# Feed-forward attention: score matmuls in pairs on two row halves, maxima on one row half, weighted values in two query halves

### What does this kernel compute?

```python
q = (x @ qw + qb).reshape(B, S, 16, 8).transpose(0, 2, 1, 3)
k = (x @ kw + kb).reshape(B, S, 4, 8).transpose(0, 2, 1, 3)
v = (x @ vw + vb).reshape(B, S, 4, 8).transpose(0, 2, 1, 3)
k = jnp.repeat(k, 4, axis=1)
v = jnp.repeat(v, 4, axis=1)
scores = jnp.einsum('bhqd,bhkd->bhqk', q, k) / np.sqrt(8)
attn = jax.nn.softmax(scores, axis=-1)
out = jnp.einsum('bhqk,bhkd->bhqd', attn, v)
...
src = rmsnorm(x + out @ ow + ob)
h = gelu(einsum('ecd,edf->ecf', padded_x, w1))   # 8 experts, 256 wide
src = src + weighted(einsum('ecf,efd->ecd', h, w2))
```

### What does the change do?

The operands of the even heads of a pair are held on rows 0 to 49, those of the odd heads on rows 64 to 113 (48 rows of products and 2 of the shift); the zeroed copy is gone. The two score matmuls of a pair follow each other on the two row halves, into two banks. A matmul for a maximum uses the 48 rows of one half: 16 in a row on the first half, then 16 on the second. The weighted values of a step are issued in two halves of 256 queries, the second after the second pair. All maxima run in the attention now, none in the experts. Operand loads of a unit go from 12 to 18 transfers, shift loads from 2 to 4. The pause in the list of small pieces is 4 steps, not 12.

```diff
-        q_op = fsb("q_op", [P, F_HEADS, T], BF16)
-        k_op = fsb("k_op", [P, 2, F_KV, T], BF16)
+        q_op = fsb("q_op", [P, F_HEADS // 2, T], BF16)
+        k_op = fsb("k_op", [P, F_KV, T], BF16)
...
-        REST = 12
+        REST = 4
...
-        SLOT_LOADS = 6 + 3 * 2
+        SLOT_LOADS = 2 * (6 + 3)
...
+            r, p = divmod(h, 2)
+            rows = slice(TILE * r, TILE * r + PRODUCTS)
...
-            pe.matmul(PS[:, first + n % number, :], q_op[:, REP * u + h, qt * P:(qt + 1) * P],
-                      k_op[:, 0, u, half * HALF:(half + 1) * HALF], start=True, stop=True).then_inc(F["mx"], 1)
+            pe.matmul(PS[:, MAX_AT + n % MAX_BANKS, :], q_op[rows, 2 * u + p, qt * P:(qt + 1) * P],
+                      k_op[rows, u, half * HALF:(half + 1) * HALF], start=True, stop=True).then_inc(F["mx"], 1)
...
-        def maxima_plan(tail, more):
-
-            units = F_KV if more and not tail else F_KV - 1
+        def maxima_plan(more):
+
+            units = F_KV if more else F_KV - 1
...
-            def scores(g, heads):
+            def scores(g, p):
                 u, st = divmod(g, STEPS)
                 qh, kt = st // NT, st % NT
-                for h in heads:
-                    i = g * REP + h
-                    if i >= SCORE_BANKS:
-                        pe.wait_ge(F["p"], i - SCORE_BANKS + 1)
-                    pe.matmul(PS[:, i % SCORE_BANKS, :], k_op[:, 1, u, kt * P:(kt + 1) * P],
-                              q_op[:, REP * u + h, qh * HALF:(qh + 1) * HALF], start=True, stop=True).then_inc(F["sc"], 1)
+                i = g * REP + 2 * p
+                if i + 1 >= SCORE_BANKS:
+                    pe.wait_ge(F["p"], i + 2 - SCORE_BANKS)
+                for r in range(2):
+                    rows = slice(TILE * r, TILE * r + PRODUCTS + 2)
+                    pe.matmul(PS[:, (i + r) % SCORE_BANKS, :], k_op[rows, u, kt * P:(kt + 1) * P],
+                              q_op[rows, 2 * u + p, qh * HALF:(qh + 1) * HALF], start=True, stop=True).then_inc(F["sc"], 1)
...
-            def values(g):
+            def values(g, part):
...
+                cols = slice(part * HALF // 2, (part + 1) * HALF // 2)
...
                 for h in range(REP):
-                    ins = pe.matmul(PS[32 * h:32 * h + 32, 6, :], v_aug[:, kt, u, :], probs[:, g % 2, h, :],
-                                    start=(kt == 0), stop=(kt == NT - 1))
-                ins.then_inc(F["pv"], 1)
+                    ins = pe.matmul(PS[32 * h:32 * h + 32, 6, cols], v_aug[:, kt, u, :], probs[:, g % 2, h, cols],
+                                    start=(kt == 0 and part == 0), stop=(kt == NT - 1 and part == 1))
+                if part:
+                    ins.then_inc(F["pv"], 1)
...
+                scores(g, 0)
+                maxima(4 * g)
+                if g:
+                    values(g - 1, 0)
+                maxima(4 * g + 1)
+                scores(g, 1)
+                maxima(4 * g + 2)
+                if g < len(beside) and beside[g]:
+                    piece_tensor(pe, beside[g], tail, more)
+                if g:
+                    values(g - 1, 1)
+                maxima(4 * g + 3)
...
-                maxima_tensor(pe, 0, F_KV - 1, n, BESIDE_AT)
```

More of the change, by code:

```diff
@@ L38 @@
 REP = F_HEADS // F_KV
-SHIFT = 64
+PRODUCTS, TILE = 48, 64
 EXPERTS, FF, CAPACITY = 8, 256, 1280
@@ L806, in program @@
         """.split()}
-        f_fills = [(k_op[0:SHIFT, :, :, :], 0.0), (k_op[SHIFT:, 0, :, :], 0.0), (k_op[SHIFT:, 1, :, :], 1.0),
+        f_fills = [(k_op[TILE - 32:TILE, :, :], 1.0), (k_op[2 * TILE - 32:, :, :], 1.0),
                    (v_aug[:, :, :, F_DIM + 1:], 0.0), (v_aug[:, :, :, F_DIM:F_DIM + 1], 1.0), (ones[:, :], 1.0),
                    (count[:, 0, :], 0.0)]
-        blank = signal("f_blank")
         weights_in = signal("f_weights_in")
@@ L1106, in operands_sync @@
                 for qp in range(3 - kp):
-                    sp.dma_start(q_op[row:row + F_DIM, REP * u:REP * (u + 1), :],
-                                 q_dram[qp, REP * F_DIM * u:REP * F_DIM * (u + 1)].rearrange("(h d) n -> d h n", d=F_DIM)
-                                 ).then_inc(ld[u], 16)
+                    src_ = q_dram[qp, REP * F_DIM * u:REP * F_DIM * (u + 1)].rearrange("(p r d) n -> r d p n", r=2, d=F_DIM)
+                    for r in range(2):
+                        rows = slice(TILE * r + row, TILE * r + row + F_DIM)
+                        sp.dma_start(q_op[rows, 2 * u:2 * u + 2, :], src_[r]).then_inc(ld[u], 16)
                     row += F_DIM
-                rows = slice(row - F_DIM * (3 - kp), row)
                 part = k_dram[kp, F_DIM * u:F_DIM * (u + 1), :]
                 src_ = part[None, :, :].to_broadcast([3 - kp, F_DIM, T])
-                for ver in range(2):
-                    sp.dma_start(k_op[rows, ver, u, :], src_).then_inc(ld[u], 16)
+                for r in range(2):
+                    rows = slice(TILE * r + row - F_DIM * (3 - kp), TILE * r + row)
+                    sp.dma_start(k_op[rows, u, :], src_).then_inc(ld[u], 16)
         def operands_loaded(sp):
@@ L1125, in program, with maxima_tensor, shift_tensor, maxima_vector @@
         SCORE_BANKS, MAX_BANKS = 3, 3
[L1127 to L1131, removed]
+        MAX_AT = SCORE_BANKS
+        def maxima_tensor(pe, u, k, n):
             h, qt, half = n // (2 * NT), n // 2 % NT, n % 2
-            if at == MAXIMA_AT and i >= number or n >= number:
-                pe.wait_ge(F["mxd"], i - number + 1)
+            r, p = divmod(h, 2)
+            rows = slice(TILE * r, TILE * r + PRODUCTS)
+            if k or n >= MAX_BANKS:
+                pe.wait_ge(F["mxd"], k * NM + n + 1 - MAX_BANKS)
             if n == 0 and k:
                 pe.wait_ge(F["lo2"], k)
-            pe.matmul(PS[:, first + n % number, :], q_op[:, REP * u + h, qt * P:(qt + 1) * P],
-                      k_op[:, 0, u, half * HALF:(half + 1) * HALF], start=True, stop=True).then_inc(F["mx"], 1)
-        def shift_tensor(pe, k, at=MAXIMA_AT):
+            pe.matmul(PS[:, MAX_AT + n % MAX_BANKS, :], q_op[rows, 2 * u + p, qt * P:(qt + 1) * P],
+                      k_op[rows, u, half * HALF:(half + 1) * HALF], start=True, stop=True).then_inc(F["mx"], 1)
+        def shift_tensor(pe, k):
             pe.wait_ge(F["m"], k + 1)
-            pe.transpose(PS[0:REP * NT, at[0], 0:P], m_tok[:, :], ident[:, :]).then_inc(F["mt"], 1)
-        def maxima_vector(dve, k, n, at=MAXIMA_AT):
-            first, number = at
+            pe.transpose(PS[0:REP * NT, MAX_AT, 0:P], m_tok[:, :], ident[:, :]).then_inc(F["mt"], 1)
+        def maxima_vector(dve, k, n):
             dve.wait_ge(F["mx"], k * NM + n + 1)
@@ L1148, in maxima_vector, with shift_vector @@
                 dve.wait_ge(F["m"], k)
-            dve.tensor_reduce(mpart[:, n:n + 1], PS[:, first + n % number, :], AX, ALU.max).then_inc(F["mxd"], 1)
-        def shift_vector(dve, u, k, at=MAXIMA_AT):
+            dve.tensor_reduce(mpart[:, n:n + 1], PS[:, MAX_AT + n % MAX_BANKS, :], AX, ALU.max).then_inc(F["mxd"], 1)
+        def shift_vector(dve, u, k):
             dve.wait_ge(F["mxd"], (k + 1) * NM)
@@ L1158, in shift_vector @@
             dve.wait_ge(F["mt"], k + 1)
-            dve.tensor_scalar(sh[:, u, 0, :], PS[0:REP * NT, at[0], 0:P], -1.0, None, ALU.mult).then_inc(F["hi2"], 1)
+            dve.tensor_scalar(sh[:, u, 0, :], PS[0:REP * NT, MAX_AT, 0:P], -1.0, None, ALU.mult).then_inc(F["hi2"], 1)
             dve.wait_ge(F["hi2"], k + 1)
-            dve.scalar_tensor_tensor(sh[:, u, 1, :], PS[0:REP * NT, at[0], 0:P], -1.0, sh[:, u, 0, :], ALU.mult,
+            dve.scalar_tensor_tensor(sh[:, u, 1, :], PS[0:REP * NT, MAX_AT, 0:P], -1.0, sh[:, u, 0, :], ALU.mult,
                                      ALU.subtract).then_inc(F["lo2"], 1)
@@ L1166, in shift_sync @@
             for i in range(2):
-                sp.dma_start(q_op[SHIFT + i:SHIFT + i + 1, REP * u:REP * (u + 1), :].rearrange(
-                    "o h (j n) -> o (h j) n", n=P), sh[:, u, i, :]).then_inc(F["shl"], 16)
-        def maxima_plan(tail, more):
-            units = F_KV if more and not tail else F_KV - 1
+                for r in range(2):
+                    row = TILE * r + PRODUCTS + i
+                    sp.dma_start(q_op[row:row + 1, 2 * u:2 * u + 2, :].rearrange("o p (j n) -> o (p j) n", n=P),
+                                 sh[2 * NT * r:2 * NT * (r + 1), u, i, :]).then_inc(F["shl"], 16)
+        SHIFT_LOADS = 4
+        def maxima_plan(more):
+            units = F_KV if more else F_KV - 1
             plan, done, ahead = [], 0, NM * 4 // AHEAD
@@ L1177, in maxima_plan @@
                     now.append((done // NM - 1, None))
-                due = quarter * AHEAD // 4 if quarter <= ahead else NM + int((quarter - ahead) * PACE / 4)
+                due = quarter * AHEAD // 4 + 1 if quarter < ahead else NM + 1 + (quarter - ahead) * PACE // 4
```

(98 more changed lines are left out.)

### What does the profiler show before the change?

One profiled execution on the slowest core, in us unless ns is written; L12 is line 12 of the kernel. 1 busy time (PEld: TensorE's weight loads), 2 busy tenths in 40 slices (PEclk: granted clock), 3 DMA queues, 4 the chain that ended last, 5 costly groups with the idle time before them and its releaser, 6 DMA issues.

```text
span 4158.0 us, 59306 instructions
## 1 busy us (share of the span) xinstructions
PE 3549.6 (85%) x20114; PEld 1968.6 (47%) x20306; DVE 2958.4 (71%) x8467; ACT 1959.2 (47%) x3734; POOL 730.8 (18%) x544
## 2 busy tenths in 40 slices
PE   5676675698998998987999999999698998999997
PEld 4565664122235234245677767777122225234245
DVE  5978978786848758724786867776786848858813
ACT  3333322276674665653333333333266673664652
POOL 3222222000000000000554545454100000000000
PEclk8777777699999999998999999999699999999998
DMA  2011010100010010000000000000200010010000
GB/s 59 1 31 23 8 31 27 33 22 13 1 33 2 1 33 1 1 1 32 1 1 1 1 1 1 1 1 3 58 21 13 1 33 2 1 33 1 1 1 21
DMA packets 63023, 57.56 MB, mean 14 GB/s; under 512 B 12480, under 2 KB 46592, under 8 KB 62720
## 3 DMA queue, kind: packets, MB, share of 16 engines
q1 hardware_dynamic: 62720, 53.77, 5.1%
HBM read 41.03 MB, written 12.19 MB: 13 GB/s over the span
## 4 chain that ended last, share of the span: by engine, by line
PE 67%; DVE 18%; DMA 4%; ACT 4%; issue 3%; SPq 2%; PEld 1%; PEldq 0%; another core or an unknown queue 0%; DVEq 0%; ACTq 0%; POOL 0%; POOLq 0%
PE ps L1205 11%; PE ps L1195 9%; PE ps L1137 9%; PE ps L1573 5%; PE ps L1308 5%; PE ps L1327 5%; PE ps L1601 5%; DVE mpart L1149 4%; DVE work L651 4%; DVE best L648 3%; PE ps L1587 2%; PE ps L1484 2%; DMA k_op<-k_dram 2%; ACT probs L1278 2%; PE ps L560 2%
## 5 line engine op out<-in xcount | busy, mean ns | idle before, releaser
L1149 DVE TENSOR_REDUCE mpart<-ps 128x1 f32<-128x512 f32 x2048 | 1282.8, 684 | 316.7 <-PE ps L1137 255.0
L1278 ACT ACTIVATE probs<-ps 128x512 f32<-128x512 f32 x2048 | 1059.8, 602 | 448.1 <-PE ps L1195 433.4
L1195 PE MATMUL ps<-q_op,k_op 128*128 128x512 bf16 x1980 | 653.8, 387 | 125.8 <-ACT probs L1278 51.8
L1137 PE MATMUL ps<-k_op,q_op 128*128 128x512 bf16 x1924 | 697.6, 401 | 73.4 <-DMA k_op<-k_dram 37.5
L1205 PE MATMUL ps<-probs,v_aug 128*32 128x512 f32 x4096 | 551.1, 610 | 2.3 <-ACT probs L1278 0.4
L1137 PEld LDWEIGHTS ps<-k_op,q_op 128*128 128x128 bf16 x2048 | 170.1, 98 | 626.9 <-DVE mpart L1149 437.5
L1195 PEld LDWEIGHTS ps<-q_op,k_op 128*128 128x128 bf16 x2048 | 191.8, 98 | 579.9 <-ACT probs L1278 364.5
L1629 ACT ACTIVATE c_p<-ps,c_shift 128x128 f32<-128x128 f32 (+7 forms) x256 | 190.4, 744 | 529.2 <-DVE c_shift L1673 529.2
L1719 POOL TENSOR_TENSOR c_p<-c_p,c_rec 128x128 f32<-128x128 f32 (+7 forms) x256 | 293.6, 1148 | 265.4 <-DVE c_rec L1680 264.7
L1371 DVE SCALAR_TENSOR_TENSOR src<-ps,wt,src 128x128 f32<-128x128 f32 x512 | 144.1, 344 | 260.3 <-PE ps L1327 260.3
L1601 PEld LDWEIGHTS ps<-c_pT,c_v 128*128 128x128 f32 x2304 | 286.4, 192 | 56.9 <-issue 49.0
(11 more groups left out here) (230 smaller groups left out, 4743.8 us busy)
## 6 DMA issues: line engine op xcount, KB each, us to landing
q_op<-q_dram SPq DMA_DIRECT2D x192, 64.0 KB
v_win<-v_dram SPq DMA_DIRECT2D x32, 320.0 KB, 7.3
q_dram<-q_part SPq DMA_DIRECT2D x24, 256.0 KB, 2.2
k_op<-k_dram SPq DMA_DIRECT2D x64, 48.0 KB
v_dram<-v_tok SPq DMA_DIRECT2D x4, 512.0 KB, 3.4
f_w<-in_L_ffn_w SPq DMA_DIRECT2D x2, 1024.0 KB
k_op<-k_dram SPq DMA_DIRECT2D x64, 32.0 KB
out<-x SPq DMA_DIRECT2D x1, 2048.0 KB, 8.7
```

The source lines that it names most:

```text
L1137: pe.matmul(PS[:, first + n % number, :], q_op[:, REP * u + h, qt * P:(qt + 1) * P], k_op[:, 0, u, half * HALF:(half + 1) * HALF], start=T ...
L1149: dve.tensor_reduce(mpart[:, n:n + 1], PS[:, first + n % number, :], AX, ALU.max).then_inc(F["mxd"], 1)
L1195: pe.matmul(PS[:, i % SCORE_BANKS, :], k_op[:, 1, u, kt * P:(kt + 1) * P], q_op[:, REP * u + h, qh * HALF:(qh + 1) * HALF], start=True, st ...
L1278: act.activation(probs[:, g % 2, h, :], PS[:, i % SCORE_BANKS, :], ACT.Exp, scale=scale).then_inc(F["p"], 1)
```

### How fast was the old version?

| | us |
|---|---|
| time, median of 3 (4160.2 to 4163.12) | 4161.57 |
| span of the profiled execution | 4158.0 |
| TensorE matmul busy (85%) | 3549.6 |
| VectorE busy (71%) | 2958.4 |
| ScalarE busy (47%) | 1959.2 |
| VectorE, maxima, x2048 | 1282.8 |
| ScalarE, exponentials, x2048 | 1059.8 |
| TensorE, matmuls for the maxima, x1924 | 697.6 |
| TensorE, score matmuls, x1980 | 653.8 |
| TensorE, weighted values, x4096 | 551.1 |

### Faster or slower?

The edit cost 15.5% of the run time.

The changed kernel is slower: 4795.62 us median (4781.87 to 4848.56) against 4160.89 us, a ratio of 1.155 with a 95% interval of 1.149 to 1.161. The profiled execution took 4783.0 us against 4158.0 us.

What follows compares the result with a forecast made beforehand. The prediction took TensorE as the limit where the change acts. It summed 60 us from the first and last two entries and 76 us from the four middle ones, less 8 us for transfers: about 128 us, so 4033 us, range 3960 to 4105.

Steps and rivals of the forecast that it cites:

- TensorE sets the pace of a step; VectorE's floor is about 2.5 us: Attention steps where the change acts: TensorE is the limit at 3.04 us a step; VectorE's four maxima need about 2.5 us.
- A pair runs side by side and saves 0.43 us; two blocks of values take back 0.2 us; net 0.2 to 0.25 us a step: Attention steps: paired matmuls overlap, less one more shape change; 13 to 16 us in 64 steps, about 60 us in all.
- 64 maxima leave the experts: 14 us a middle entry: Experts of the four middle batch entries, where TensorE is busy 61.68 of 62 us: 64 x 0.22 = 14 us saved each.
- They come back in the attention with room to spare, 5 us gained there: Middle entries' attention: takes over the experts' maxima, TensorE about 198 and VectorE about 184 of 222 us; only 5 us gained.
- Six more transfers a unit cost 5 to 10 us where a section waits for its operands: Operand loads: six more small transfers a unit may cost 5 to 10 us where a section waits for its operands.
- The sum, 128 us saved: Whole kernel: 60 + 76 - 8, about 128 us saved, so 4033 us.
- The strongest way to the other side: All 512 steps: pairs do not overlap, shape changes cost 0.2 us each; about 4250 us; slower by over 0.2% had 0.10.
- a lower granted clock on half-empty rows: TensorE: a lower clock would do the same as failed pairs, about 4250 us; no chance of its own.

### Why was the prediction wrong?

**The main cause of the measured outcome is TensorE's clock.** The change gave score matmuls and maxima 48 or 50 rows of the array, where they had 128, and with that the granted clock in the feed-forward attention fell from nearly always 2.4 GHz to mostly 1.2 GHz. In 50 us of the first batch entry TensorE was busy all 50.00 us at a clock of 0.50, and a step took 4.80 us, against 3.04 us before. The kernel went from 4161 to 4796 us. Two runs show that it is the height. The kernel before, with nothing changed but 66 rows named for 128 of which the rest were zeros, took 4716 us and had the same clock of 0.50. The changed kernel, with only its matmuls for the maxima put back to 128 rows, took 4207 us with a clock of 1.00 in the same stretch.

**The price of the clock.** A mean clock of 0.740 over 4783 us means (1 - 0.740) / 0.5, or 52%, of the span at the lower level: 2487 us, against 657 us before (0.921 over 4158 us). An estimate from this and the steps: 1830 us more at half clock, in which a step took 4.80 us that takes 2.64 at full clock, lose about 1830 x (1 - 2.64 / 4.80) = 820 us. Without that loss the changed kernel would have ended near 3960 us, at the edge of the forecast range. No run shows that, and not all of the 1830 us consists of such steps; a form of this kernel that keeps both the short matmuls and the full clock wasn't tried.

**What sets it off, and what keeps it.** In both kernels TensorE pauses twice, 0.7 to 1.2 us and then 0.8 us, when the maxima of a unit (one key head) end and their transpose waits for VectorE. In the first block of the kernel before, the clock read 1.00 ahead of fifteen such pauses; it fell right behind three of them and was back within 9 us. In the changed kernel it fell behind the transpose at 853.74 us and read 0.50 from 856 to 1090 us, even though TensorE was hardly ever idle in between; behind one other transpose, at 1635.66 us, where only the second of the two pauses stood, it stayed at 1.00. At three rises, near 829, 1147 and 1181 us, float32 pieces at full height stood just ahead. So the pause alone is not the cause (it was there before), and it isn't more slack: the kernel before with 66 rows paused for the same 0.72 and 0.78 us, and its clock then read 0.50 until beyond 1100 us. What goes with the rows in these traces is above all how long the clock stays down. That the pause is the trigger is only read from the traces; no run took it away, and other short idle stretches do it too (1.68 us at 1202 us in the changed kernel, where TensorE waited for ScalarE).

**Steps of the prediction, one by one.**

- *TensorE sets the pace of a step; VectorE's floor is about 2.5 us.* Held at full clock where a step has four maxima: the changed kernel with one block of values ran such a step in 2.65 us. Where a step has five, as in about the first thirteen of an entry, VectorE was the limit: from 1148 to 1165 us of the changed kernel, at a clock of 1.00, its 28 maxima followed each other without a gap, and the steps lasted 2.86 to 2.99 us.
- *A pair runs side by side and saves 0.43 us; two blocks of values take back 0.2 us; net 0.2 to 0.25 us a step.* The net was undersized: a step with four maxima at full clock took 2.64 us, 0.40 us less than 3.04. Both terms were near: two blocks alone in the kernel before cost 0.25 us, and two matmuls do run beside others. But it isn't the pair that does: its two matmuls follow each other (two take 0.60 us at 1151.97 us), and a maximum starts together with the first of them on the other row half. What was left out is a wait. In the kernel before the last score matmul of a step starts 0.22 us late, since it needs a bank that ScalarE still reads: its weight load, below, waits 0.53 us for an exponential, and the two matmuls take 0.81 us, not 0.59. In the changed step no such gap stands. By these rows 3.04 - 0.43 - 0.22 + 0.25 = 2.64 us.

```profile
987.43 0.81 PE L1195 MATMUL ps<-q_op,k_op 128*128 128x512 bf16 x2
987.84 0.10 PEld L1195 LDWEIGHTS ps<-q_op,k_op 128*128 128x128 bf16 x1 [0.53 <-ACT probs L1278]
```

- *64 maxima leave the experts: 14 us a middle entry.* Held: the experts' part went from 67.0 us (1233.06 to 1300.02) to 53.1 us (1422.22 to 1475.31), at a clock of 1.00.
- *They come back in the attention with room to spare, 5 us gained there.* Not seen: in the changed kernel with full-height maxima, at a clock of 0.97, the attention of a middle entry took 236.9 us, against 223.1 before, and the whole entry 290.0 us, against 290.1; its step was no shorter (3.07 us, against 3.04), since the changes of shape ate what the pairs gave. With the short maxima no whole entry ran at full clock.
- *Six more transfers a unit cost 5 to 10 us where a section waits for its operands.* Not seen: ScalarE's wait ahead of the second entry was 7.46 us, against 8.02 before, and the first block's attention began 82.5 us after the table load that precedes it, against 88.3.
- *The sum, 128 us saved.* This failed, because every duration in it was taken at 2.4 GHz and I assumed that the clock stays. A middle entry, from one experts' start to the next, took 364.7 us (1422.22 to 1786.89) and not 290.1 (1233.06 to 1523.15).
- *The strongest way to the other side.* It named, in half a sentence, "a lower granted clock on half-empty rows", and gave it 4250 us together with changes of shape. The mechanism was the right one, but it was priced as a surcharge of 0.2 us a step. Its price is far higher: a matmul that adds 0.22 us at full clock adds 0.43 at half clock (two take 1.06 us, one 0.63, in the kernel before with 66 rows), and the changed kernel's step goes from 2.64 to 4.80 us. Over 512 steps such a case costs hundreds of us, and it deserved its own chance.

**A rule on the clock that bears on it.** The Trainium skill, TensorE: Matmul & The Clock Gate, What's actually happening, says that the clock is set by "how busy the PE has been recently" and that "activity releases the throttle". Taken as the busy time of the profile, that rule would have kept the changed kernel at 2.4 GHz; the trace disagrees, with 50.00 of 50 us busy at 0.50, and the measurement decides: here the clock also went with how many rows the matmuls named, at the same busy time.

### What carries over to other kernels?

Before cutting the rows of TensorE's instructions, ask what the cut does to the granted clock: a matmul on fewer rows is not faster by itself, and it can halve the speed of everything around it. A zero row that looks like waste may be what brings the clock back; the test is cheap, since it needs only the slices of two operands. When a sum rests on durations at full clock and the change alters how the array is filled, price the case in which the clock falls as a case of its own, nearly twice TensorE's time in that stage (4.80 for 2.64 us a step here), and read the clock beside the busy time: 100% busy at 0.50 is not a full engine.

### What did the runs show of the hardware?

- A busy TensorE can stay at 1.2 GHz: 50.00 of 50 us busy at 0.50 with matmuls of 48 and 50 rows, and 48.89 of 50 with 66 rows. The rows named count, not only whether a half is in use, for 66 rows don't fit one half; nor do the zeros in the data explain it, since the kernel before had them and read 1.00 in the same 50 us.
- The state depends on what came before: the same short matmuls ran at 1.00 from 832 to 852 us and at 0.50 after the next pause. With full-height matmuls the clock can fall behind such a pause too (0.57 from 1072 to 1076 us in the kernel before), but it read 1.00 again from 1076 to 1080 us.
- A change of shape (128 rows, a row half, column groups of 32) starts the next matmul 0.10 us later than one of the same shape would. The changed kernel with full-height maxima has eight of them in a step, where the kernel before has two: some 0.6 us, about what two pairs side by side (0.43 us) and the wait for ScalarE that is gone (0.22 us) give back, for a step of 3.07 us against 3.04. The kernel before with short maxima has six, and a step of 3.25 us.
- Two matmuls on different row halves can run side by side: a pair takes 0.39 us, the time of one, where full-height maxima stand around it.
